# A gated cross-attention block with a quantized feed-forward: loads issued in steps, turns respread, row maxima split by bank, scale chains by single elements

### What is the reference?

```python
def attention(q, k, v):            # causal, keys = values = ctx, by chunks of 128 with a running maximum
    scores = einsum('bhqd,bhkd->bhqk', q, kj) * 16 ** -0.5
    scores = where(j0 + k_off > q_idx, -inf, scores)
    ...                            # softmax with the row maximum subtracted, then times vj
def ste(v, axis):                  # quantize to whole steps and back
    scale = maximum(max(abs(v), axis) / 127, 1e-8)
    return clip(round(v / scale), -127, 127) * scale
def ffn(x, w_gate_up, w_down):     # 256 -> 2 x 704 -> 256
    gate_up = ste(x, -1) @ ste(w_gate_up, -1).T
    h = silu(gate) * up
    return ste(h, -1) @ ste(w_down, -1).T
x = x + tanh(g_xattn) * attention(layernorm(x), ctx, ctx)
x = x + tanh(g_ffn) * ffn(layernorm(x), w_gate_up, w_down)
```

### What was edited?

The first loads are issued in steps, each after an earlier one has landed; the down weights move from ScalarE's queue to the end of SyncE's, before the gate and up weights. `TURNS` is laid out anew. From the eighth unit on a row maximum is two reductions, one for each PSUM bank, and the mask of a bank waits for its own. Pairs of two-element operations in `mean_x` and `scales_x` become single-element ones. The steps behind a batch's attention are spread over more slots, and the orders of all engines behind the slots are laid anew.

```diff
 TURNS = {
-    "start": [("k", 0), ("k", 1)],
-    "first": [("q", 0), ("q", 1)],
-    ("lead", 0): [("k", 2)],
...
-    ("slot", 7): [("o", 0), ("o", 1), ("q2", 4)],
-    ("slot", 8): [("k", 6), ("s", 1)],
-    ("slot", 9): [("q", 6), ("w", 1)],
-    ("slot", 10): [("k", 7)],
-    ("slot", 11): [("q2", 5), ("q", 7)],
-    ("slot", 12): [("s", 2), ("w", 2)],
...
-    ("slot", 14): [("q2", 6)],
-    ("slot", 15): [("x", 0)],
+    "start": [("k", 0)],
+    "first": [("q", 0), ("k", 1)],
+    ("lead", 0): [("q", 1), ("k", 2)],
...
+    ("slot", 7): [("o", 0), ("o", 1)],
+    ("slot", 8): [("k", 6), ("k", 7)],
+    ("slot", 9): [("q", 6), ("q", 7)],
+    ("slot", 10): [("q2", 4), ("w", 0)],
+    ("slot", 11): [("q2", 5)],
+    ("slot", 12): [("s", 2)],
...
+    ("slot", 14): [("q2", 6), ("w", 2)],
+    ("slot", 15): [("x", 0), ("w", 1)],
...
+            load_x(1)
+            sp.wait_ge(s["x_in0"], 16)
+            load_x(2)
+            sp.wait_ge(s["ctx_in0"], 16)
+            load_ctx(1)
+            sp.wait_ge(s["x_in2"], 16)
+            load_x(3)
+            load_ctx(2)
+            load_ctx(3)
+            sp.dma_start(wd_sb[:, :, 0:I], wd_t).then_inc(s["wd_in"], 16)
             sp.dma_start(wgu_sb[:, :, :], wgu_t).then_inc(s["wgu_in"], 16)
...
-                dve.tensor_reduce(to, ps, AX.X, ALU.max, negate=True).then_inc(s["p1_free"], 1)
+                if k < LEAD:
+                    dve.tensor_reduce(to, ps, AX.X, ALU.max, negate=True).then_inc(s["p1_free"], 2)
+                else:
+                    for g in range(2):
+                        dve.tensor_reduce(to[:, g], ps[:, g], AX.X, ALU.max, negate=True).then_inc(s["p1_free"], 1)
...
-                dve.tensor_scalar(rstd2[:, two], mv2[:, :, 1], LN_EPS, None, ALU.add).then_inc(s["eps2"], 1)
+                for t in range(QT):
+                    if b == B - 1:
+                        dve.tensor_scalar(neg_mean3[:, t:t + 1], mv2[:, t, 0:1], -1.0, None, ALU.mult)
+                    last = dve.tensor_scalar(rstd2[:, QT * b + t:QT * b + t + 1], mv2[:, t, 1:2], LN_EPS, None, ALU.add)
+                last.then_inc(s["eps2"], 1)
...
-                link("x_links", dve.tensor_tensor(amp[:, two], cmax[:, two], rstd2[:, two], ALU.mult))
-                link("x_links", dve.tensor_scalar(sx[:, two], amp[:, two], 1.0 / QMAX, QUANT_EPS, ALU.mult, ALU.max))
+                for n in ones:
+                    last = dve.tensor_scalar(amp[:, n], cmax[:, n], rstd2[:, n], 1.0 / QMAX, ALU.mult, ALU.mult)
+                link("x_links", last)
+                for n in ones:
+                    last = dve.tensor_scalar(sx[:, n], amp[:, n], QUANT_EPS, None, ALU.max)
+                link("x_links", last)
...
-            post = [normalise, residual_1, centre, scale_x]
+            post = [normalise, residual_1, stats_x, centre, largest_x, scales_x]
...
-                if i < 4:
-                    w_scales(i)
-                if i == 4:
+                if i in (0, 2, 4, 5):
+                    w_scales((0, 2, 4, 5).index(i))
+                if i == 1:
                     stats(3)
...
+                    if k >= LEAD:
+                        pe.wait_ge(s["p1_free"], 2 * k - 1 + g)
...
```

More of the change, by code:

```diff
@@ L43 @@
 TURNS = {
-    "start": [("k", 0), ("k", 1)],
-    "first": [("q", 0), ("q", 1)],
-    ("lead", 0): [("k", 2)],
-    ("lead", 1): [("q", 2)],
-    ("lead", 2): [("q2", 0), ("k", 3)],
+    "start": [("k", 0)],
+    "first": [("q", 0), ("k", 1)],
+    ("lead", 0): [("q", 1), ("k", 2)],
+    ("lead", 1): [("q", 2), ("q2", 0)],
+    ("lead", 2): [("k", 3)],
     ("lead", 3): [("q", 3), ("q2", 1)],
-    ("slot", 0): [("k", 4)],
+    ("slot", 0): [("k", 4), ("q", 4)],
     ("slot", 1): [("q2", 2), ("s", 3)],
[L52 to L56, removed]
-    ("slot", 7): [("o", 0), ("o", 1), ("q2", 4)],
-    ("slot", 8): [("k", 6), ("s", 1)],
-    ("slot", 9): [("q", 6), ("w", 1)],
-    ("slot", 10): [("k", 7)],
-    ("slot", 11): [("q2", 5), ("q", 7)],
-    ("slot", 12): [("s", 2), ("w", 2)],
+    ("slot", 2): [("q", 5)],
+    ("slot", 3): [("w", 3), ("s", 0)],
+    ("slot", 4): [("k", 5), ("w", 4)],
+    ("slot", 5): [("q2", 3)],
+    ("slot", 6): [("s", 1)],
+    ("slot", 7): [("o", 0), ("o", 1)],
[4 more added lines that the diff above has]
+    ("slot", 12): [("s", 2)],
     ("slot", 13): [("o", 2), ("o", 3)],
-    ("slot", 14): [("q2", 6)],
-    ("slot", 15): [("x", 0)],
+    ("slot", 14): [("q2", 6), ("w", 2)],
+    ("slot", 15): [("x", 0), ("w", 1)],
     ("slot", 16): [],
@@ L68 @@
 }
-KEEP = {"start": 7, ("lead", 3): 2, ("slot", 16): 2}
+KEEP = {"start": 6, ("slot", 16): 2}
 JOBS = [job for jobs in TURNS.values() for job in jobs]
@@ L260, in _, with load_x, load_ctx @@
             sp.dma_start(x_sb[:, 0, :], x_t[:, 0, :]).then_inc(s["x_in0"], 16)
-            for b in range(1, B):
+            def load_x(b):
                 sp.dma_start(x_sb[:, 2 * b:2 * b + 2, :], x_t[:, 2 * b:2 * b + 2, :]).then_inc(s[f"x_in{b}"], 16)
-                if b > 1:
-                    sp.dma_start(ctx_sb[:, 2 * b:2 * b + 2, :], ctx_t[:, 2 * b:2 * b + 2, :]).then_inc(s[f"ctx_in{b}"], 16)
+            def load_ctx(b):
+                sp.dma_start(ctx_sb[:, 2 * b:2 * b + 2, :], ctx_t[:, 2 * b:2 * b + 2, :]).then_inc(s[f"ctx_in{b}"], 16)
+            load_x(1)
[8 more added lines that the diff above has]
+            sp.dma_start(wd_sb[:, :, 0:I], wd_t).then_inc(s["wd_in"], 16)
             sp.dma_start(wgu_sb[:, :, :], wgu_t).then_inc(s["wgu_in"], 16)
@@ L355, in _ @@
                 select(j)
-                if j < 4:
-                    round_w(j)
+                if j in (1, 3, 5, 6):
+                    round_w((1, 3, 5, 6).index(j))
+                if j == 2:
+                    rstd(3)
                 if j == 4:
@@ L360, in _ @@
                     k_copy(7)
-                if j == 5:
-                    rstd(3)
+                if j == 7:
                     ln(6)
                     ln(7)
-                if j in (9, 15, 23):
-                    rstd_x({9: 0, 15: 1, 23: 2}[j])
+                if j in (10, 16, 23):
+                    rstd_x((10, 16, 23).index(j))
             def times_up(n):
@@ L404, in _ @@
             rstd_x(B - 1)
+            scale_out(0)
+            residual(0)
             times_up(3)
-            scale_out(0)
             times_up(4)
-            residual(0)
             scale_out(1)
+            residual(1)
             times_up(5)
+            times_up(6)
             scale_out(2)
-            times_up(6)
             scale_out(3)
-            residual(1)
             residual(2)
@@ L424, in _ @@
             act.dma_start(x_sb[:, 1, :], x_t[:, 1, :]).then_inc(s["x_in0b"], 16)
-            for b in range(2):
-                act.dma_start(ctx_sb[:, 2 * b:2 * b + 2, :], ctx_t[:, 2 * b:2 * b + 2, :]).then_inc(s[f"ctx_in{b}"], 16)
+            act.dma_start(ctx_sb[:, 0:2, :], ctx_t[:, 0:2, :]).then_inc(s["ctx_in0"], 16)
             act.wait_ge(s["ctx_in0"], 16)
@@ L429, in _ @@
                 act.copy(k_pad[:, n, :, 0:HD], heads(ctx_sb[:, n])).then_inc(s["k_first"], 1)
-            act.dma_start(wd_sb[:, :, 0:I], wd_t).then_inc(s["wd_in"], 16)
             job = [0]
@@ L498, in _ @@
                     take_o(i // UNITS - 1)
-                if i == 11:
+                take(("slot", i))
+                if i == 13:
                     round_x(0)
-                take(("slot", i))
             exponential(17)
             take("end")
-            round_x(1)
             exponential(18)
@@ L508, in _ @@
             exponential(21)
+            round_x(1)
             exponential(22)
+            exponential(23)
             take_x_late(1, ps_o2[0])
-            exponential(23)
             act.activation(table_probe[:, :], tg[:, :], ACT.Silu)
@@ L553, in _ @@
             round_x(2)
+            take_x_late(2, ps_t[1])
             silu(2)
-            take_x_late(2, ps_t[1])
             round_h(0)
+            silu(3)
             take_h(0)
-            silu(3)
             round_h(1)
@@ L564, in _ @@
             silu(4)
-            scale_y(1)
             take_h(2)
             round_x(3)
+            scale_y(1)
+            take_x_late(3, ps_t[0])
             silu(5)
-            take_x_late(3, ps_t[0])
             round_h(3)
@@ L671, in residual_1 @@
                                                       op0=ALU.mult, op1=ALU.add))
-                stats_x(b)
             def stats_x(b):
@@ L680, in mean_x @@
             def mean_x(b):
-                two = slice(QT * b, QT * b + QT)
                 for t in range(QT):
@@ L684, in mean_x @@
                 dve.wait_ge(s["mean2"], QT * b + QT)
-                if b == B - 1:
-                    dve.tensor_scalar(neg_mean3[:, :], mv2[:, :, 0], -1.0, None, ALU.mult)
-                dve.tensor_scalar(rstd2[:, two], mv2[:, :, 1], LN_EPS, None, ALU.add).then_inc(s["eps2"], 1)
+                for t in range(QT):
[3 more added lines that the diff above has]
```

(95 more changed lines are left out.)

### Where does the old version spend its time?

The page is one execution under the profiler, slowest core; times in us unless marked ns, Lnnn a source line. Parts: engine busy times, 40 slices in busy tenths (PEclk is TensorE's granted clock), DMA queues, the critical chain, the costliest instruction groups (busy, mean ns, idle before and its releaser), DMA issues.

```text
span 124.4 us, 3022 instructions
## 1 busy us (share of the span) xinstructions
PE 104.1 (84%) x1183; PEld 64.1 (52%) x1194; DVE 95.0 (76%) x193; ACT 75.8 (61%) x109; POOL 64.1 (52%) x97
## 2 busy tenths in 40 slices
PE   6989888798999989987999799998744797697590
PEld 2367665465777547666764454473411463363350
DVE  5667874999963459892379795979999988999942
ACT  2362423568556936857845458459934759999630
POOL 6729900388859212433222433446854564889950
PEclk9999999999999999999999999999997569999999
DMA  3999800000000000000000000000000000100232
GB/s 106 279 355 384 251 1 0 0 5 3 0 5 0 5 0 3 0 8 0 0 5 0 0 5 0 0 5 0 0 0 0 0 5 0 41 4 0 84 131 80
DMA packets 5341, 5.49 MB, mean 44 GB/s; under 512 B 592, under 2 KB 5072, under 8 KB 5328
## 3 DMA queue, kind: packets, MB, share of 16 engines
q1 hardware_dynamic: 4368, 3.93, 9.8%
q10 hardware_dynamic: 960, 1.38, 3.2%
HBM read 4.26 MB, written 1.05 MB: 43 GB/s over the span
## 4 chain that ended last, share of the span: by engine, by line
PE 54%; DVE 30%; ACT 9%; issue 5%; ACTq 0%; DVEq 0%
PE psum L967 16%; DVE q_pad L644 10%; PE psum L919 4%; PE psum L954 3%; PE psum L1004 3%; PE psum L951 3%; PE psum L981 3%; DVE hmax L759 3%; PE psum L1090 3%; PE psum L867 3%; PE psum L932 2%; PE psum L1118 2%; PE psum L908 2%; PE psum L1083 2%; PE psum L1009 2%
## 5 line engine op out<-in xcount | busy, mean ns | idle before, releaser
L644 DVE TENSOR_REDUCE q_pad<-psum 128x4 f32<-128x1024 f32 (+1 forms) x24 | 29.0, 1223 | 16.6 <-PE psum L967 16.5
L327 POOL TENSOR_SCALAR_AFFINE_SELECT probs<-probs 128x512 f32<-128x512 f32 (+1 forms) x24 | 18.9, 789 | 39.3 <-ACT probs L475 39.3
L475 ACT ACTIVATE probs<-psum 128x1024 f32<-128x1024 f32 x24 | 24.4, 1024 | 21.5 <-PE psum L981 13.0
L967 PE MATMUL psum<-kT,qT 17*128 17x256 f32 (+1 forms) x256 | 24.1, 341 | 1.1 <-ACT qT L455 1.1
L967 PEld LDWEIGHTS psum<-kT,qT 17*128 17x128 f32 x256 | 16.8, 185 | 7.1 <-issue 6.3
L981 PE MATMUL psum<-qT,kT 17*128 17x256 f32 x128 | 16.3, 402 | 0.0
L455 ACT COPY qT<-psum 128x512 f32<-128x512 f32 x16 | 9.1, 586 | 7.7 <-PE psum L919 7.3
L981 PEld LDWEIGHTS psum<-qT,kT 17*128 17x128 f32 x128 | 10.2, 184 | 0.7 <-ACT qT L455 0.3
L919 PE MATMUL psum<-ident,q_pad 128*128 128x128 f32 x64 | 9.8, 282 | 0.8 <-DVE q_pad L644 0.4
L373 POOL TENSOR_TENSOR kT<-kT,qT 128x704 f32<-128x704 f32 x5 | 8.4, 1679 | 3.2 <-ACT kT L521 2.1
L1004 PE MATMUL psum<-probs,k_pad 128*17 128x256 f32 x128 | 9.8, 385 | 0.0
(11 more groups left out here) (110 smaller groups left out, 210.2 us busy)
## 6 DMA issues: line engine op xcount, KB each, us to landing
wgu_sb<-in_L_ffn_w_gate_up_dram SPq DMA_DIRECT2D x1, 1408.0 KB, 12.4
out_dram<-o_sb SPq DMA_DIRECT2D x8, 128.0 KB, 1.7
x_sb<-in_x_dram SPq DMA_DIRECT2D x3, 256.0 KB, 6.3
wd_sb<-in_L_ffn_w_down_dram ACTq DMA_DIRECT2D x1, 704.0 KB, 8.0
ctx_sb<-in_ctx_dram ACTq DMA_DIRECT2D x2, 256.0 KB, 5.5
ctx_sb<-in_ctx_dram SPq DMA_DIRECT2D x2, 256.0 KB, 7.1
x_sb<-in_x_dram ACTq DMA_DIRECT2D x1, 128.0 KB, 2.9
x_sb<-in_x_dram SPq DMA_DIRECT2D x1, 128.0 KB, 2.7
```

What stands on the lines that cost most here:

```text
L327: pool.affine_select(out=ap, in_=ap, compare_op=ALU.is_ge, fill=0.0, base=0, pattern=[[0, n_blocks], [1, P]], channel_multiplier=-1).then_ ...
L475: act.activation(probs[:, j % RING, :], p2_pair(j), ACT.Exp, scale=SCALE).then_inc(s["probs_made"], 1)
L644: dve.tensor_reduce(to, ps, AX.X, ALU.max, negate=True).then_inc(s["p1_free"], 1)
L967: last = pe.matmul(to, rows(qT, row)[:, n, c, :], keys, start=False, stop=(r == 3), skip_group_check=True)
```

### What were the times without the change?

| | before |
|---|---|
| median of 3 runs | 126.97 us (126.59 to 127.16) |
| the profiled execution's own time, its span | 126.82 us, 124.4 us |
| busy: TensorE, VectorE, ScalarE, GpSimd | 84%, 76%, 61%, 52% |
| chain that ended last: TensorE, VectorE, ScalarE, issue | 54%, 30%, 9%, 5% |
| granted TensorE clock, share of full speed: whole span, 90 to 100 us, 100 to 110 us | 0.97, 0.75, 0.91 |

### Faster or slower?

Run time went down by 5.6%.

| | before | after |
|---|---|---|
| median, 4 runs each beside one another | 126.81 us (126.59 to 127.16) | 119.78 us (119.02 to 120.60) |
| profiled execution, its span | 126.82, 124.4 us | 120.50, 118.8 us |
| busy: TensorE, VectorE, ScalarE, GpSimd | 84, 76, 61, 52% | 86, 79, 64, 54% |
| chain: TensorE, VectorE, ScalarE, issue | 54, 30, 9, 5% | 47, 36, 3, 7% |

The ratio of the times is 0.9444, with an interval of 0.9357 to 0.9532. The four runs of the changed kernel are not one cluster: 119.02, 119.07, 120.50 and 120.60 us. The profiled one is of the upper pair.

The account below looks back on a forecast made before the run. No single engine bounds the kernel: the wait for data, the 17 slots, then VectorE's chain set its end in turn. 1.2 + 1.8 + 0.3 + 2.1 + 0.4 = 5.8 us off 126.97 gave 121.2 us, between 118.3 and 124.6.

Parts of the forecast that it names:

- Even turns: In the 17 slots: evening out TensorE's turns recovers 1.8 us of the 4.5 us above 17 x 2.8.
- The row maximum bank by bank: In the slots: first mask goes out under the second half of the reduction; about 0.3 us net saved.
- Two elements against one: Behind the slots, on VectorE: short operations replace two-element ones stretched by GpSimd's products; 2.6 less 0.5, 2.1 us saved.
- The tail's new orders and a smaller dip of the clock: At the kernel's end: new orders and a smaller clock dip together save 0.4 us.
- Stepped loads: At the start: fewer transfers in flight bring the context's first copy about a microsecond earlier, lead units follow; 1.2 us saved.
- The way to the other side: Whole kernel slower, 128.5 us: halves overlap nothing, TensorE binds slots, later loads hold first exponential; chance of slower 0.06.

### Why the time fell, and where the prediction was off

The forecast of 121.2 us (118.3 to 124.6) was right: 119.78 us, 7.0 us less. It rested on the right two stretches and had their sizes wrong. That its sum came near is partly luck: the slots and the third batch gave 2.9 us more than forecast, while the start and the stretch between those two gave 3.0 us less.

**The main cause** is two gains of about equal size in the traces, 7.1 us together. The 17 slots, from the first to the seventeenth exponential, fell from 50.34 to 46.51 us. The slots' new turns alone, put into the kernel before, gave 1.40 of these 3.83 us and took it to 124.92 us beside 127.09. The row maximum in two halves gives another 1.18 us in the changed kernel, where whole ones put back took the slots to 47.69 us. The other 1.25 us come with the new orders, the lead, the loads and the start, and were not tried apart. The stretch from the third batch's normalising to the last batch's fell from 11.45 to 8.20 us. Single-element operations alone, in the kernel before, took it to 8.51 us and the kernel to 124.70 us beside 126.49, because these operations no longer wait for GpSimd. But the new orders take away much of the same wait: with the pairs put back into the changed kernel the stretch took 9.21 us. The two parts overlap, and the 3.25 us are not the worth of the single elements by themselves.

**Even turns, forecast at 1.8 us.** Spreading the turns was to recover part of the time that the slots took beyond a round without other work. The mechanism was right. The new turns alone shortened the slots by 1.40 us, and the whole set of turns and orders, with whole row maxima, by 2.65. The step that fell short was to count only the turns. Which of the other parts gives the remaining 1.25 us stays open.

**The row maximum bank by bank, forecast at 0.3 us.** The first mask was to go out under the second half of the reduction. It does: in the changed kernel a pair of halves ran from 21.86 to 23.15 us, and the first mask started at 22.76. The split is worth 1.2 us in the slots of the finished kernel and 0.24 us in the slots of before, where the kernel did not get faster (ratio 1.0059). The forecast's 0.3 us does not follow from its own figures: 0.2 us won and 0.13 us lost a round are 1.2 us over 17 rounds. That these figures meet the finished kernel is in part luck, for back to back the two halves take 1.30 us against 1.24 for a whole one, so the split costs 0.06 us a round rather than 0.13. The term depends on the slots around it. That more slots turn on the row maximum once their turns are even is the likely reason, and not shown.

**Two elements against one, forecast at 2.1 us.** Two-element operations were to wait out GpSimd's products, and single-element ones not. This held best. In the kernel before, an operation of two elements lasted 1.64 us and ended at 91.85 us, as GpSimd's product of 704 elements did at 91.83; another 1.20 us, to the end of the product before. With a third of 0.94 us ahead of the centring, these would give 3.2 us if each fell to 0.2, where the forecast counted 2.6 ahead of the added issues. As single-element operations beside the same products they took 0.14 to 0.21 us each. With pairs put back into the changed kernel it took 121.62 us, about 2 us more. The Trainium skill's page "SBUF — State Buffer", section "Who interferes with whom", says that an instruction of VectorE with two inputs in SBUF contends with a GpSimd instruction that reads SBUF, and that the second to issue waits for the whole of the first. The traces agree: a two-element product that began 0.05 us after GpSimd's operation lasted 1.63 us and ended with it. That sentence does not reach the operation of 1.64 us, a scale with one input, which waited all the same. The same section says that a VectorE reduction never contends on this chip, and no reduction was stretched here (those of 704 elements took 0.87 to 0.89 us, beside GpSimd's operations and away from them). The count of elements does not decide alone: a reciprocal of two elements took 0.17 us inside GpSimd's products.

The forecast missed that the wait moves on. With single elements alone in the kernel before, the stretch to the last batch's normalising shrank by 2.94 us, and the next operation of sixteen elements then waited out the same product, 1.49 us against 0.23 when free. In the changed kernel that operation lasts 0.91 us. With single elements alone about half of the gain in that stretch was lost again behind it: the tail grew from 31.4 to 32.8 us.

**The tail's new orders and a smaller dip of the clock, forecast at 0.4 us.** The tail went from 31.4 to 31.1 us, 0.29 less, and the dip is gone in that trace: the granted clock between 90 and 100 us is 1.00, against 0.75 before and 0.70 with single elements alone. With eight multiplications of zeros at the start it was 0.90, and the tail took 31.3 us. The new orders were not run without the rest, so what they are worth by themselves, and what the clock is worth, stays open.

**Hand-back between slots and third batch, not forecast.** The stretch grew by 1.10 us. The second batch's largest value and scales moved from the last slot to right ahead of the third batch's normalising, and last from 77.63 to 79.53 us there, where VectorE had idled 0.76 us before: 1.9 - 0.76 = 1.1 us. This is read from the two traces; no run tried it.

**Stepped loads, forecast at 1.2 us.** With fewer transfers in flight the context's first copy was to start about a microsecond sooner. This step was wrong. It started at 5.17 us in place of 5.36, and that is no gain either: in four traces with the new loads it started between 5.08 and 5.55 us, in four with the old ones between 5.08 and 5.36. In the profiled execution the first row maximum even came 0.77 us later (10.83 against 10.06 us). There TensorE worked at 1.2 GHz from its first multiplication until about 9.4 us: masks of 512 columns took 0.43 us each, against 0.21 at 2.4 GHz. In the seven other traces it also began at the lower level and had left it by 7.4 us; with pairs put back, the same start and a copy only 0.09 us sooner, the first row maximum came at 9.27 us. Why it stayed longer is open. The change took work out from in front of the first key transposes and left a gap of 0.88 us there, but in other traces the upper level came in spite of gaps of 0.80 and 1.53 us. Two more multiplications of zeros in front, which left 0.38 us of idle time, gave four runs from 119.3 to 119.9 us, where the changed kernel had two near 119.0 and two near 120.5. The two groups may come from this start; that is not shown.

**The way to the other side, 128.5 us,** needed the halves not to overlap, TensorE to bound the slots, and VectorE's gain to be swallowed. Its one priced term, 2.2 us on top of 126.97, makes 129.2; the 128.5 is not added up. The halves do overlap, and the slots still had waits to give.

### What carries over to other kernels?

Where a tiny VectorE operation lasts a microsecond and ends together with a GpSimd operation, the wait is GpSimd's: make it one element wide or move it, and then see which wider operation next in line inherits the wait. The two remedies may overlap: here single elements alone took a stretch from 11.45 to 8.51 us, new orders with the pairs kept took it to 9.21, and both together to 8.20. Price a split or a reorder in the schedule that it will stand in: the same split was worth 0.24 us in the slots of before and 1.2 us in the new ones. When an engine's first work comes earlier or is cut, look at how long its first full-size instructions take, in more than one trace: masks of 512 columns took 0.43 us here in one trace and 0.21 us at the same place in others.

### What was not expected of the hardware?

- Single-element operations of VectorE that take another tile's element as their scalar ran beside GpSimd's 704-element products at 0.14 to 0.21 us each. Scales and products of two elements and scales of sixteen waited, up to 1.64 us; a reciprocal of two (0.17 us) and one of sixteen out of PSUM (0.25 us) did not.
- TensorE's rows showed half its rate, 1.2 GHz, from its first multiplication at 1.23 us to about 9.4 us, while the granted clock of that stretch reads 1.00. In the seven other traces the upper rate came by 7.4 us, in two of them in spite of idle gaps of 0.80 and 1.53 us at the place where this trace has 0.88 us, so the gap alone does not decide it.
- Fewer transfers in flight did not bring the first context sooner (5.08 to 5.55 us in four traces with them, 5.08 to 5.36 in four without); the 16 DMA engines were 0.99 busy between 2 and 4 us with either.
